# A megakernel's orders of work rewritten on all engines, from the attention's states to LSTM step 4

## The edit

Only the order of work changes, with a few waits that go with it; no arithmetic is added or dropped. VectorE: the states of attention can be cut at any time step, and group 1's are now cut 4, 2, 2; the part of the denominator that needs only the keys is split from the part that needs the gates (gated); the FP4 rounding, statistics and norms between the expert pairs stand elsewhere. TensorE: the expert groups are divided in other places around the transposes and gate biases. GpSimd and ScalarE: the weight work starts inside the adds and pairs of group 0. On all engines LSTM steps 1 to 4 are written out instead of looped, with layer 1's input product apart from its recurrent one and the VectorE cell apart from the state.

```diff
--- before.py
+++ after.py
@@ -525,37 +525,51 @@
...
-            add_scaled(0, 15)
+            add_scaled(0, 16)
             inverse_root(GT, GT)
-            add_scaled(15, 24)
+            add_scaled(16, 20)
+            weights_unit(0)
+            add_scaled(20, 23)
+            weights_unit(1)
+            add_scaled(23, 26)
             low_rows(1)
-            add_scaled(24, 28)
-            weights_unit(0)
-            weights_unit(1)
-            add_scaled(28, GT * E)
-            inverse_root(0, GT)
-            inverse_root(GT, 2)
...
+            add_scaled(26, GT * E)
+            inverse_root(0, GT)
+            weights_unit(3)
+            offset(0)
+            offset(1)
+            inverse_root(GT, 2)
+            weights_round(2)
+            weights_unit(4)
             inverse_root(GT + 2, 2)
-            for t in range(T):
-                if t >= 4 and t % 2 == 0:
+            weights_round(3)
+            offset(2)
+            offset(3)
+            weights_round(4)
+            weights_unit(5)
+            for j in range(4, TILES):
+                offset(j)
+            weights_unit(6)
+            skip(0)
+            for t in range(4, T):
+                if t % 2 == 0:
                     inverse_root(t // 2 - 2, 1)
+                if t == 4:
+                    weights_round(5)
...
-                if t < 4:
-                    offset(2 * t)
-                    offset(2 * t + 1)
-                if t >= 4 and t % 2 == 0:
+                if t % 2 == 0:
...
-                if t >= 3 and t % 2:
+                if t % 2:
...
@@ -837,37 +851,60 @@
...
-            scale_pair(0)
             keep_gates(0)
-            for m in range(1, 13):
+            for m in range(12):
                 scale_pair(m)
+            weight_magnitudes(0)
+            scale_pair(12)
+            weight_magnitudes(1)
+            scale_pair(13)
             keep_rows(1)
-            scale_pair(13)
...
+            scale_pair(15)
             exp_logits(1)
-            scale_pair(15)
-            weight_magnitudes(0)
             keep_gates(1)
-            weight_magnitudes(1)
             keep_third(0)
+            weight_magnitudes(2)
...
-            weight_magnitudes(2)
-            for t in range(1, T):
-                if t >= 2:
-                    keep_state1(t - 2)
-                if t + 2 < WP:
+            lstm_act(0, 2)
+            lstm_tanh(0, 2)
+            keep_state0(1)
+            lstm_act(1, 1)
+            lstm_tanh(1, 1)
+            weight_magnitudes(3)
+            keep_third(1)
+            lstm_act(0, 3)
+            keep_state1(0)
+            weight_magnitudes(4)
+            lstm_tanh(0, 3)
+            keep_state0(2)
+            lstm_act(1, 2)
+            lstm_tanh(1, 2)
+            lstm_act(0, 4)
+            keep_state1(1)
+            lstm_tanh(0, 4)
+            keep_state0(3)
+            lstm_act(1, 3)
+            lstm_tanh(1, 3)
+            gelu(0)
+            exp_back()
+            for t in range(4, T):
+                keep_state1(t - 2)
+                if t == 4:
+                    weight_magnitudes(5)
+                elif t + 2 < WP:
...
+                if t == 4:
+                    weight_magnitudes(6)
...
-                if t == 1:
-                    keep_third(1)
...
@@ -881,7 +918,7 @@
...
-                if t >= 3 and t % 2 and t < T - 1:
+                if t % 2 and t < T - 1:
...
@@ -1040,7 +1077,7 @@
...
-            def states(g, t0):
+            def states(g, t0, t1):
...
@@ -1048,7 +1085,7 @@
...
-                for t in range(t0, t0 + GS // 2):
+                for t in range(t0, t1):
...
@@ -1062,12 +1099,16 @@
...
             def denominator(g):
...
-                e.wait_ge(exp_ready, 2 * g + 2)
+                e.wait_ge(exp_ready, 2 * g + 1)
...
-                                                 ALU.mult, ALU.add), cc)
+                                                 ALU.mult, ALU.add), False)
+
+            def gated(g):
+                e.wait_ge(dve_chain, count[0])
+                e.wait_ge(exp_ready, 2 * g + 2)
...
@@ -1191,9 +1232,15 @@
...
+
+            def lstm_state(l, n):
...
+
+            def lstm_step(l, n):
+                lstm_cell(l, n)
+                lstm_state(l, n)
...
             def skip_stats(j):
...
@@ -1294,22 +1341,24 @@
...
-            states(0, 0)
-            states(0, GS // 2)
+            states(0, 0, GS)
             denominator(0)
+            gated(0)
...
-            states(1, 0)
+            states(1, 0, 4)
...
+            states(1, 4, 6)
             norms(0, GT, xn2_ready)
-            states(1, GS // 2)
+            states(1, 6, GS)
+            denominator(1)
...
-            denominator(1)
+            gated(1)
...
@@ -1319,48 +1368,64 @@
...
-            expert_pairs(0, 3)
-            third_stats(0, GT)
-            expert_pairs(3, 4)
+            weights_steps(0)
+            expert_pairs(0, 2)
+            weights_steps(1)
+            expert_pairs(2, 4)
...
-            expert_pairs(4, 5)
+            expert_pairs(4, 6)
+            third_stats(0, GT)
+            expert_pairs(6, 9)
             norms(0, GT, xn3_ready)
-            expert_pairs(5, 8)
+            expert_pairs(9, 13)
+            weights_maxima(1, 0, 2)
             third_stats(GT, 2)
-            expert_pairs(8, 9)
-            weights_steps(0)
-            expert_pairs(9, 10)
-            norms(GT, 2, xn3_ready)
-            expert_pairs(10, 11)
-            weights_steps(1)
-            expert_pairs(11, 13)
+            expert_pairs(13, 14)
...
-            expert_pairs(13, 14)
-            lstm_cell(0, 1)
-            expert_pairs(14, 16)
+            expert_pairs(14, 15)
+            lstm_step(0, 1)
+            expert_pairs(15, 16)
+            weights_steps(2)
+            norms(GT, 2, xn3_ready)
             third_stats(GT + 2, 2)
+            lstm_pre(0, 2)
+            lstm_step(0, 2)
+            lstm_pre(1, 1)
             norms(GT + 2, 2, xn3_ready)
-            weights_steps(2)
-            for t in range(1, T):
+            lstm_cell(1, 1)
+            lstm_pre(0, 3)
+            weights_steps(3)
+            lstm_state(1, 1)
+            lstm_step(0, 3)
+            lstm_pre(1, 2)
+            lstm_cell(1, 2)
+            lstm_pre(0, 4)
+            lstm_state(1, 2)
+            lstm_cell(0, 4)
+            weights_steps(4)
+            lstm_state(0, 4)
+            weights_maxima(1, 1, 2)
+            lstm_pre(1, 3)
+            lstm_step(1, 3)
+            weights_scales(1)
+            for t in range(4, T):
                 lstm_pre(0, t + 1)
-                if t < 3:
-                    weights_maxima(1, t - 1, 2)
-                if t >= 4 and t % 2 == 0:
+                if t % 2 == 0:
...
-                lstm_cell(0, t + 1)
+                lstm_step(0, t + 1)
+                if t == 4:
+                    weights_steps(5)
...
-                if t == 2:
-                    weights_scales(1)
-                if t >= 4 and t % 2 == 0:
+                if t % 2 == 0:
                     gained(t // 2 - 2)
-                lstm_cell(1, t)
+                lstm_step(1, t)
...
@@ -1372,7 +1437,7 @@
...
-            lstm_cell(1, T)
+            lstm_step(1, T)
...
@@ -1575,24 +1640,23 @@
...
-            expert_groups(0, 2, 3)
             gate_bias(0)
-            expert_groups(0, 3, 8)
+            expert_groups(0, 2, 8)
             wo(1)
-            expert_groups(0, 8, 15)
+            expert_groups(0, 8, 14)
             turn_second(1)
-            expert_groups(0, 15, 16)
+            expert_groups(0, 14, 16)
             gate_logits(1)
-            expert_groups(1, 0, 4)
+            expert_groups(1, 0, 3)
             turn_gates(1)
-            expert_groups(1, 4, 5)
+            expert_groups(1, 3, 4)
             gate_bias(1)
-            expert_groups(1, 5, 9)
+            expert_groups(1, 4, 13)
...
-            expert_groups(1, 9, 13)
+            expert_groups(1, 13, 14)
...
             def turn_gu(n):
...
@@ -1642,15 +1706,21 @@
...
-            def layer1(t):
+            def input_part1(t):
...
-                    e.wait_ge(hT_ready[1], t)
-                    products(1, 3, step(yt, t - 1), False, True).then_inc(l_sum[1], 1)
...
+
+            def recurrent1(t):
+                e.wait_ge(hT_ready[1], t)
+                products(1, 3, step(yt, t - 1), False, True).then_inc(l_sum[1], 1)
+
+            def layer1(t):
+                input_part1(t)
+                recurrent1(t)
...
             def turn_state0(t):
...
@@ -1747,27 +1817,42 @@
...
-            expert_groups(1, 13, 16)
+            expert_groups(1, 14, 16)
+            input_part(1)
             e.wait_ge(expert_used[1], GT * E // 2 - 1)
-            for t in range(T):
+            turn_state0(0)
+            recurrent0(1)
+            input_part1(0)
+            input_part(2)
+            turn_state0(1)
+            recurrent0(2)
+            e.wait_ge(xn3_ready, TILES)
```

(29 more changed lines are left out.)

## What the kernel has to compute

```python
h = tok(x)                       # conv over 16 frames + pooled std and max, projection, layer norm; h: (8, 128, 256)
h = h + attn(layernorm(h))       # k, v, r; out = (eu*ek*v + a)/(eu*ek + b), a = ew*a + ek*v, b = ew*b + ek; then Wo
h = h + experts(layernorm(h))    # gates = softmax of 8 logits, those under 0.1 dropped, renormalised
                                 # sum over e of gate_e * (x @ expert_w[e] + expert_b[e]), all 8 experts computed
h = h + lstm(layernorm(h))       # 2 layers, one step after the other:
                                 # gates = x @ w_ih.T + h @ w_hh.T + b
                                 # c = exp(f)*c + exp(i)*tanh(g); h = sigmoid(o)*tanh(c); then proj, gelu, skip, norm
h = h + fp4_ffn(h)               # weights and rows rounded to FP4 in blocks of 16; silu(x@Wg)*(x@Wu) @ Wd
```

## Baseline

| | |
|---|---|
| time, median of 3 runs | 498.23 us (496.53 to 499.24) |
| profiled execution | 498.66 us, span 496.9 us |
| TensorE matmul (PE) busy | 456.1 us, 92% |
| VectorE (DVE) busy | 381.1 us, 77% |
| GpSimd (POOL) busy | 200.2 us, 40% |
| ScalarE (ACT) busy | 184.5 us, 37% |
| granted TensorE clock, mean | 0.966 of full speed |
| chain that ended last, by engine | PE 41%, DVE 20%, ACT 4%, POOL 3%, issue 3% |

### One profiled run, no edit

One profiled execution on the slowest core, in us unless ns is written; L12 is line 12 of the kernel. 1 busy time (PEld: TensorE's weight loads), 2 busy tenths in 40 slices (PEclk: granted clock), 3 DMA queues, 4 the chain that ended last, 5 costly groups with the idle time before them and its releaser, 6 DMA issues.

```text
span 496.9 us, 5628 instructions
## 1 busy us (share of the span) xinstructions
PE 456.1 (92%) x1946; PEld 294.4 (59%) x1946; DVE 381.1 (77%) x692; ACT 184.5 (37%) x382; POOL 200.2 (40%) x196
## 2 busy tenths in 40 slices
PE   4899999999969999989896799999998999699997
PEld 3778888888854455768673323333323333488774
DVE  2479999879898896754695886788888876767882
ACT  1132433321632302235210145466465556434432
POOL 1355555538325131286711332323424512156541
PEclk9999999999999999789797989999999999799999
DMA  8999998842078000001000000000000000000000
GB/s 315 425 420 423 419 424 344 319 184 90 0 302 381 1 2 0 0 1 42 0 1 1 0 0 2 1 1 1 1 1 2 0 0 2 0 1 11 13 32 32
DMA packets 8139, 52.08 MB, mean 105 GB/s; under 512 B 936, under 2 KB 1968, under 8 KB 2992
## 3 DMA queue, kind: packets, MB, share of 16 engines
q1 hardware_dynamic: 8112, 51.74, 25.8%
HBM read 50.69 MB, written 1.05 MB: 104 GB/s over the span
## 4 chain that ended last, share of the span: by engine, by line
PE 41%; DVE 20%; ACT 4%; POOL 3%; issue 3%; DVEq 0%; ACTq 0%; POOLq 0%
PE ps L1426 11%; PE ps L1522 8%; PE ps L1626 8%; PE ps L1708 6%; PE ps L1741 4%; DVE pooled L1188 2%; DVE pooled L1186 2%; DVE attw L1181 2%; ACT pooled L728 1%; DVE hrow L1196 1%; DVE cst L1190 1%; DVE arena L1080 1%; DVE bst L946 1%; POOL rs L398 1%; POOL xn L479 1%
## 5 line engine op out<-in xcount | busy, mean ns | idle before, releaser
L1462 PE MATMUL ps<-arena 128*128 128x256 f32 x512 | 113.9, 384 | 9.3 <-DMA arena<-in_x 9.3
L1462 PEld LDWEIGHTS ps<-arena 128*128 128x128 f32 x512 | 98.0, 192 | 24.2 <-DMA arena<-in_x 10.8
L406 POOL TENSOR_TENSOR arena<-arena,pooled 128x2048 f32<-128x2048 f32 x16 | 58.9, 3682 | 64.5 <-DVE pooled L1013 64.5
L634 ACT ACTIVATE arena<-arena 128x2048 f32<-128x2048 f32 x16 | 30.6, 1911 | 84.1 <-POOL arena L406 84.1
L1626 PE MATMUL ps<-arena,h0T 128*64 128x512 f32 x248 | 59.3, 600 | 0.6 <-ACT h0T L733 0.6
L1008 DVE TENSOR_REDUCE pooled<-arena 128x128 f32<-128x2048 f32 x16 | 36.4, 2276 | 19.1 <-DMA arena<-in_xg 19.1
L1522 PE MATMUL ps<-high,x_high_low 128*128 128x512 f32 x128 | 41.5, 437 | 1.8 <-ACT x_high_low L684 1.0
L1426 PE MATMUL ps<-xtp,arena 128*128 128x512 f32 x96 | 41.8, 593 | 0.8 <-ACT xtp L612 0.8
L397 POOL TENSOR_SCALAR rs<-mv 128x1 f32<-128x1 f32 (+2 forms) x25 | 6.9, 278 | 86.8 <-DVE mv L950 86.8
L1011 DVE TENSOR_REDUCE pooled<-arena 128x128 f32<-128x2048 f32 x16 | 36.4, 2275 | 4.1 <-PE ps L1426 4.1
L1626 PE MATMUL ps<-arena 128*64 128x512 f32 x128 | 34.3, 660 | 3.9 <-issue 3.9
(11 more groups left out here) (170 smaller groups left out, 757.0 us busy)
## 6 DMA issues: line engine op xcount, KB each, us to landing
arena<-in_xg SPq DMA_DIRECT2D x16, 1024.0 KB, 15.7
arena<-in_x SPq DMA_DIRECT2D x15, 1024.0 KB, 13.8
arena<-in_lstm_w SPq DMA_DIRECT2D x1, 4096.0 KB, 22.8
arena<-in_convw SPq DMA_DIRECT2D x3, 1024.0 KB, 16.9
arena<-in_experts SPq DMA_DIRECT2D x1, 2048.0 KB, 9.3
arena<-in_w_gu SPq DMA_DIRECT2D x1, 1408.0 KB, 11.5
params<-in_params SPq DMA_DIRECT2D x1, 1038.0 KB, 26.1
arena<-in_convw SPq DMA_DIRECT2D x2, 512.0 KB, 6.0
```

The costliest lines, as they stand in the source:

```text
L406: pool.tensor_tensor(xg[n % XG], xg[n % XG], bc(mean[:, c % 2, cc * CR + r0:cc * CR + r0 + P].unsqueeze(2), [P, P, BS]), ALU.subtract).the ...
L634: e.activation(xg[n % XG], xg[n % XG], ACT.Square).then_inc(sq_ready, 1)
L1462: ins = e.matmul(ps[:, 2 * (c % 2) + o, 0:CR], convw[:, k, cc, o * P:(o + 1) * P], xin[:, k // 4, k % 4, cc], start=(k == 0 and cc == 0), ...
```

## Expected

The prediction took TensorE to bound the kernel from 160 us to the end. Its terms, 0.7 + 2.5 + 4.5 - 1 = 6.7 us saved, gave 491.6 us, with a range of 488 to 496.5.

## Timing with the edit

Faster: a run takes 1.3% less time than it did.

The changed kernel takes 491.49 us (median of 4 runs, 489.21 to 493.29) against 497.38 us (median of 4, 495.5 to 499.24) of the kernel before: a ratio of 0.9868, 95% interval 0.9823 to 0.9913. By the ratio that is 6.6 us faster (1.32% of 497.38), with an interval of 4.3 to 8.8 us; the medians themselves lie 5.9 us apart. The profiled execution took 490.02 us, against 498.66 us of the one before, so the two executions that were traced differ by 8.6 us, two more than the ratio gives.

The account below looks back on a forecast made before the run.

Parts of the forecast that it names:

- The bound and its locality: From 160 us to the end TensorE bounds the kernel; time it saves before about 307 us should last to the end.
- The first LSTM product 2.5 us earlier: Before LSTM step 1: with later statistics and biases and rounding in the gaps, TensorE's 3.92 us wait shrinks, saving 2.5 us.
- 4.5 us from writing out LSTM steps 2 to 4: First LSTM product to 307.4 us: interleaving products with states removes gaps and part of the slow clock, 4.5 of at most 8 us.
- the forecast's own way to a slower kernel: Written-out LSTM steps: a late norm or rounding holds the recurrence 1.5 us every step, about 502 us; chance of slower 0.07.
- Part of the slow clock should go: LSTM to 307.4 us: mean clock 0.89, eight input matmuls 3.68 us against 1.94; partial recovery, counted within the 4.5 us.
- Attention and the gate bias, 0.7 us: Before attention group 1's output product: earlier denominator and gate bias bring TensorE's 2.39 us wait for the quotient forward 0.7 us.
- ScalarE's copy 2 us later and the gates 1 us later: Group 1's rows on ScalarE: two weight magnitudes and one more pair, awaiting GpSimd, precede the copy; 1 us lost.

## Afterwards

### Why the prediction was right in its sum, and where its steps missed

The forecast was 491.6 us (488 to 496.5), by 0.7 us from attention, 2.5 us from an earlier first LSTM product, 4.5 us from the written-out LSTM steps, less 1 us for later gates. The sum held: 491.49 us, ratio 0.9868. That it held is in part luck: its largest term, the 4.5 us, stood for something that brought nothing measurable, and about as much came from TensorE's clock, which the run in front of the LSTM kept up.

**The main cause is the order of the work between the expert pairs of group 1, on VectorE above all.** With that run put back into the order of before, the kernel took 498.95 us, ratio 1.0021 to the kernel before: the whole gain gone. With that run alone kept, and the weight work that goes with it, it took 492.40 us, ratio 0.9883: most or all of the gain there. TensorE's first LSTM product waits for the thirteenth pair on VectorE. Before, statistics, norms and roundings stood between those pairs: VectorE waited 1.14 us for GpSimd's adds and spent 2.1 us on statistics and a norm of two tiles that are needed only later, and TensorE stood 3.92 us until the pair was done at 267.39 us. Now the roundings that are ready come first, the statistics of the first tiles stand later, those of the next two tiles and their norm stand behind the pair, which is done at 263.52 us, and TensorE doesn't wait.

**The bound and its locality: right.** TensorE sets the time, and nearly all that it saves ahead of the steady loop lasts: 9.9 us were saved at the fourth LSTM state in the trace and 9.0 us at the end.

**The first LSTM product 2.5 us earlier, as pairs no longer wait behind work that isn't ready: right in kind, and about right in size.** In the two traces it came 3.6 us earlier (263.92 against 267.49), with one more expert group, about 1.4 us of work, already done. But a part of the 3.6 us is the clock of the stages ahead: the output product took 5.41 us before and 3.61 us after. Counted from the output product of attention's group 0, in kernels that all took 3.72 us for that of group 1, the LSTM product came after 80.33 us in the old order and after 78.2 and 78.4 us in the new, 2.0 us earlier. The forecast for that point was 0.7 + 2.5 - 1 = 2.2 us. The reading behind it was off in one thing: VectorE waited not only for statistics (1.14 us) but also for TensorE's expert products (0.43 and 0.96 us), and the larger part came from moving ready work of 2.1 us behind the pair.

**4.5 us from writing out LSTM steps 2 to 4: wrong.** This is the step that failed. With steps 2 to 4 back in loops and the rest of the change kept, the kernel took 490.16 us (ratio 0.9862), no slower. Writing out does remove waits of 1.31 and 2.81 us for states and turns the fourth state 1.9 us sooner. But it puts new ones behind it: 0.83 us for a state's copy, which ScalarE starts only after the gelu and two table loads of 1.28 us each, and 1.13 us for another copy, which stands on ScalarE behind work that waits for VectorE, now with the FP4 roundings of two weight parts (2.2 us) in one step. At the sixth state 0.8 us of the 1.9 are left. That a rounding holds the recurrence was the forecast's own way to a slower kernel; it came true in one step, not in all. The microseconds that I gave to the writing out came from the experts' run in front of it, by way of the clock.

**"Part of the slow clock should go": right, and undersized.** I named the clock only as a part of those 4.5 us. In the kernel before with its two waits filled by matmuls that nobody reads, and nothing else changed, the time fell by 4.1 us (ratio 0.9918; 2.6 to 5.5 us): some 60% of the 6.6 us, though both intervals are wide. The granted clock between the first LSTM product and the fourth state rose from 0.89 to 1.00. So the stop of 3.92 us cost more than its own length: the eight matmuls behind it took 3.68 instead of 1.94 us, and the eight at the next wait 3.45. A second reading agrees that the clock is not the whole of it: at the same mean clock of 0.972, two runs of the changed kernel took 492.95 and 493.29 us and four of the kernel before 495.92 to 496.72 us, 3.3 us between their means. The Trainium skill, "TensorE: Matmul & The Clock Gate", section "The HAM clock gate", says that "the default state is throttled, and activity releases the throttle". By that rule filler matmuls pay where nothing else can run, and the filled kernel agrees.

**Attention and the gate bias, 0.7 us: right at its place, too small to be measured as time.** With this part put back the kernel took 491.42 us (ratio 0.9898), which can't be told from the whole change. In the traces of two kernels that differ in this part alone, the new order has the output product start 0.8 us and the first LSTM product 0.6 us sooner.

**ScalarE's copy 2 us later and the gates 1 us later: about right.** The two first traces hide it: there the copy began 0.8 us later (234.75 against 233.96) and the gates on VectorE ended slightly earlier (the last of their steps starts at 242.26 against 242.60), because the output product had run slowly in the kernel before. In two kernels that turned group 1's rows at the same 229.92 us, one with the old places of the weight work and one with the new, the copy began at 230.99 and 233.47 us, 2.5 us later, and the last step of the gates at 239.65 and 240.99 us, 1.3 us later. The timeline of ACT of the kernel after shows the queue ahead of the copy:

```profile
230.33 0.46 ACT L730 ACTIVATE arena<-arena 128x304 bf16<-128x304 f32 x1 [1.98 <-POOL arena L460]
230.70 0.83 ACT L716 ACTIVATE arena<-ps,lg 128x256 f32<-128x256 f32 x2
233.45 0.46 ACT L730 ACTIVATE arena<-arena 128x304 bf16<-128x304 f32 x1 [1.93 <-POOL arena L460]
233.81 0.82 ACT L716 ACTIVATE arena<-ps,lg 128x256 f32<-128x256 f32 x2
234.75 1.03 ACT L691 ACTIVATE arena<-ps 128x1024 f32<-128x1024 f32 x1
```

Two magnitudes (L730) wait 1.98 and 1.93 us for GpSimd, with the copy (L691) behind them. TensorE waits 2.15 us for it, and 2.20 us with attention's old order, so the wait comes with the weight work and not with attention. A kernel with the copy moved ahead of the magnitudes wasn't tried, so what that is worth is open. It is also open how the gain divides between the single moves within VectorE's run: only the run as a whole was put back.

### What to carry to other kernels

Look first at the wait of the bounding engine that ends last, and fill the gaps of the engine that it waits for with work that is ready, not with work that must itself be waited for. Price a stop of TensorE with the slow matmuls behind it: here, six idle matmuls in two waits won 4.1 us in the old order, against 6.6 us for the whole rewrite. What one stage gains can be lost in the queue of another engine behind it: of 1.9 us at the fourth LSTM state 0.8 were left two states later. Time a rewrite of many parts part by part: two of three parts of this one brought nothing measurable. And compare two traces only over stretches in which the clock ahead was alike: the first pair of traces here showed 3.6 us where kernels with the same early clock showed 2.0.

### What the runs showed of the hardware

- A stop of the same length didn't always cost the clock. In the kernel before, the wait of 2.62 us, which followed the one of 3.92 us, had low-clock matmuls behind it (3.45 us for eight). With the experts' run alone kept, and also with only the LSTM steps looped again, a wait of 2.81 us at the same call was followed by the same eight at 1.94 us: there no stop of 3.92 us stood ahead of it, and the clock had been full since before 263 us.
- The low clock differs between executions of the same instructions. The expert products of group 0 start alike in all traces, after a wait of about 1.15 us. In the trace of the changed kernel they ran at the low rate until 212.9 us, while with its LSTM steps looped, and that stretch the same, they were at full rate from 203.4 us. The output product of attention's group 1 took 5.41 us in the kernel before, and 3.72 us when the two later waits were filled, behind the same wait of 2.39 us. The Trainium skill, "TensorE: Matmul & The Clock Gate", section "The HAM clock gate", says that the number of slow matmuls at a kernel's start varies from run to run; these traces show the same in the middle of a kernel. One pair of traces can therefore be some 2 us off the ratio of the runs, as here (8.6 against 6.6 us).
- The spread of the times goes with the clock. The 16 runs of the kernel before on one chip had a mean granted clock between 0.962 and 0.972; the two at 0.962 took 500.84 and 500.92 us, the four at 0.972 495.92 to 496.72 us.
